# Token order, one stored copy of q and k, and where outputs are divided, in an attention and expert kernel

### Which function is being tuned?

```python
def attention(x, ...):                       # b=4, s=2048, e=256, 16 heads of 16
    q, k, v = x @ Wq.T + bq, x @ Wk.T + bk, x @ Wv.T + bv
    q_hel = einsum('bshd,hed->bshe', qh, Whel) + bhel      # 64 features a head; k_hel alike
    qn = _l2norm(q_hel.reshape(b, s, h, p, 2)).transpose(0, 2, 3, 1, 4)
    qn, kn = _scramble(qn), _scramble(kn)    # swapaxes(t, -1, -2).reshape(b, h, p, s, 2)
    helical = einsum('bhpsc,bhptc->bhst', qn, kn) / p
    dot = einsum('bshd,bthd->bhst', qh, kh) / sqrt(hd)
    attn = softmax(0.5 * dot + 0.5 * helical, axis=-1)
    out = einsum('bhst,bthd->bshd', attn, vh).reshape(b, s, e)
    return out @ Wo.T + bo

def ffn(X, ...):                             # one shared expert, 8 routed, 2 used by a token
    shared = silu(X @ sW1 + sb1) @ sW2 + sb2
    activation = sqrt(softplus(X @ routing_W.T + expert_bias))
    combine = activation kept for the two largest, 0 elsewhere
    hdn = silu(einsum('nd,edh->enh', X, rW1) + rb1)
    y = einsum('enh,ehd->end', hdn, rW2) + rb2
    return shared + einsum('ne,end->nd', combine, y)

xn = _layernorm(x)
return x + attention(xn, ...) + ffn(xn, ...)
```

### What was edited?

Tokens of a tile are loaded so that even and odd tokens lie in different blocks, and q and k are stored once, the even tokens of a batch in the first half of a row and the odd ones in the second. QE, KE and the ScalarE copies that made them go; `attention` reads its feature sources from QS and KS. The feature copies from PSUM put even and odd columns apart, and the placing DMAs write in pieces of 512 columns. At a tile's change VectorE takes all values and logits before the low halves of the first two q blocks, and ScalarE loads its table after rounding them. Outputs are divided by their sums inside `attention`, behind the work for the next heads, and stored later in the DMA queue's order; `project` loads them divided, six tiles ahead in place of three, and writes rows in the natural order.

```diff
         with nc.Block() as block:
 
             @block.sync
             def _(sp):
+                def token_rows(of, t):
+
+                    return of[bass.ds(t * TOK, TOK), :].rearrange("(g p q) e -> p q g e", g=2, q=2)
+
                 def load_x(t, j):
 
-                    sp.dma_start(x[:, j], a["x"][bass.ds(t * TOK, TOK), :].rearrange("(s p) e -> p s e", p=P)).then_inc(x_in[j], 16)
+                    sp.dma_start(x[:, j].rearrange("p (q g) e -> p q g e", q=2), token_rows(a["x"], t)).then_inc(x_in[j], 16)
 
                 def store_y(t):
                     sp.wait_ge(y_ready, 2 * t + 2)
-                    sp.dma_start(a["PART"][bass.ds(t * TOK, TOK), :].rearrange("(s p) e -> p s e", p=P), y[:, :, :]).then_inc(y_out, 16)
+                    sp.dma_start(token_rows(a["PART"], t), y[:, :, :].rearrange("p (q g) e -> p q g e", q=2)).then_inc(y_out, 16)
 
...
@@ -184,8 +185,8 @@
                             rows = dst[bass.ds(b * H + (m % 2) * 8, 8)]
                             for part, (src, ready) in enumerate(((qk_hi, qk_hi_ready), (qk_lo, qk_lo_ready))):
                                 sp.wait_ge(ready, t * 4 + m + 1)
-                                sp.dma_start(rows[:, part, :, j * TOK:(j + 1) * TOK],
-                                             src[:, m, :].bitcast(F32)).then_inc(qk_out, 16)
+                                sp.dma_start(rows[:, part].rearrange("h d (q t) -> h d q t", q=2)[:, :, :, j * TOK // 2:(j + 1) * TOK // 2],
+                                             src[:, m, :].bitcast(F32).rearrange("p (q t) -> p q t", q=2)).then_inc(qk_out, 16)
                             if m == 1:
                                 sp.wait_ge(vr_out, (t + 1) * SUB)
...
@@ -198,14 +199,6 @@
                         for k in range(2):
                             sp.dma_start(gate_b[:, k * 4:(k + 1) * 4, :],
                                          a["GS"][k * 4:(k + 1) * 4, :].rearrange("(o e) t -> o e t", o=1).broadcast_to([P, 4, TOK])).then_inc(gate_in[k], 16)
-                        for part, (tile, ready) in enumerate(((pairs_hi, pairs_hi_ready), (pairs_lo, pairs_lo_ready))):
-                            sp.wait_ge(ready, t + 1)
-                            for m in range(4):
-                                dst = a["QE"] if m < 2 else a["KE"]
-                                rows = dst[bass.ds(b * H + (m % 2) * 8, 8)]
-                                for parity in range(2):
-                                    sp.dma_start(rows[:, parity, part, :, j * TOK // 2:(j + 1) * TOK // 2],
-                                                 tile[:, m, parity, :]).then_inc(pairs_out, 16)
...
                     act.wait_ge(qk_ready, t * 4 + m + 1)
                     if m == 0:
                         wait(act, qk_out, t * QK_OUT)
-                        wait(act, pairs_hi_ready, t)
                     act.activation(qk_hi[:, m, :], ps_qk[m], ACT.Identity, bias=a["bqk_sb"][:, m:m + 1]).then_inc(qk_hi_ready, 1)
-
-                def pairs_of(t, tile, of, ready, done):
-                    act.wait_ge(ready, t * 4 + 4)
-                    for m in range(4):
-                        last_copy = act.activation(tile[:, m], of[:, m, :].bitcast(F32).rearrange("p (t o) -> p o t", o=2), ACT.Copy)
-                    last_copy.then_inc(done, 1)
 
                 def copy_gate_t(t):
                     act.wait_ge(gate_t_ready, t + 1)
@@ -308,20 +293,15 @@
                 def batch(b, first, last):
                     for j in range(TILES):
                         t = b * TILES + j
-                        act.preload_act_table_set(LN_SET)
                         round_qk(t, 0)
                         round_qk(t, 1)
+                        act.preload_act_table_set(LN_SET)
                         act.wait_ge(router_step, t * ROUTER_STEPS + 1)
                         act.activation(ex[:, :, :], absl[:, :, :], ACT.Exp, scale=-1.0).then_inc(exp_ready, 1)
                         round_qk(t, 2)
                         act.wait_ge(router_step, t * ROUTER_STEPS + 2)
                         act.activation(logs[:, :, :], one_ex[:, :, :], ACT.Ln).then_inc(log_ready, 1)
                         round_qk(t, 3)
-                        wait(act, pairs_out, t * PAIRS_OUT)
-                        if first and j == 0:
-                            act.wait_ge(w_lo_ready, 2)
-                        pairs_of(t, pairs_hi, qk_hi, qk_hi_ready, pairs_hi_ready)
-                        pairs_of(t, pairs_lo, qk_lo, qk_lo_ready, pairs_lo_ready)
...
@@ -484,8 +464,6 @@
 
                 def low_qk(t, m):
                     dve.wait_ge(qk_hi_ready, t * 4 + m + 1)
-                    if m == 0:
-                        wait(dve, pairs_lo_ready, t)
                     dve.scalar_tensor_tensor(out=qk_lo[:, m, :], in0=ps_qk[m], scalar=a["bqk_sb"][:, m:m + 1],
                                              in1=qk_hi[:, m, :].bitcast(F32), op0=ALU.add,
                                              op1=ALU.subtract).then_inc(qk_lo_ready, 1)
@@ -566,11 +544,8 @@
                             ins.then_inc(router_step, 1)
                             dve.wait_ge(router_step, t * ROUTER_STEPS + next(router))
 
-                        low_qk(t, 0)
                         wait(dve, v_out, t * 16)
-                        take_vr(t, j, 0)
-                        low_qk(t, 1)
-                        for s in range(1, SUB):
+                        for s in range(SUB):
                             take_vr(t, j, s)
                         dve.wait_ge(vr_out, (t + 1) * SUB)
 
@@ -579,6 +554,8 @@
                         if not (first and j == 0):
                             for e in range(NX - LATE_LOWS, NX):
                                 low_hid(t - 1, j - 1, e)
+                        low_qk(t, 0)
+                        low_qk(t, 1)
                         dve.wait_ge(exp_ready, t + 1)
...
@@ -716,13 +696,13 @@
             def _(sp):
                 def load_src(n, w):
 
-                    part = (a["QE"], a["KE"])[w][bass.ds(n, 1)]
+                    rows = (a["QS"], a["KS"])[w][bass.ds(n, 1)]
                     for parity in range(2):
-                        r = 3 * D * parity
+                        r, at = 3 * D * parity, parity * HALF
                         sp.dma_start(src[w][r:r + 2 * D, :].bitcast(F32),
-                                     part[:, parity].rearrange("o a d t -> (o a d) t")).then_inc(src_in[w], 16)
+                                     rows.rearrange("o a d t -> (o a d) t")[:, at:at + HALF]).then_inc(src_in[w], 16)
                         sp.dma_start(src[w][r + 2 * D:r + 3 * D, :].bitcast(F32),
-                                     part[:, parity, 0].rearrange("o d t -> (o d) t")).then_inc(src_in[w], 16)
+                                     rows[:, 0].rearrange("o d t -> (o d) t")[:, at:at + HALF]).then_inc(src_in[w], 16)
 
                 def load_hel_w(n):
                     sp.dma_start(hel_w[:, :, :].bitcast(F32),
@@ -749,8 +729,8 @@
                     sp.wait_ge(low_ready, 2 * n + w + 1)
                     for dst, tile in ((rows_a[w][s][0:HX, :], first), (rows_a[w][s][HX:P, :], second), (rows_b[w][s][0:HX, :], third)):
                         for c in range(2):
-                            sp.dma_start(dst[:, c * HALF:(c + 1) * HALF].bitcast(F32),
-                                         tile[c * HX:(c + 1) * HX, :].bitcast(F32)).then_inc(placed, 16)
+                            sp.dma_start(dst.bitcast(F32).rearrange("p (q c i) -> p q c i", q=2, c=2)[:, :, c, :],
+                                         tile[c * HX:(c + 1) * HX, :].bitcast(F32).rearrange("p (q i) -> p q i", q=2)).then_inc(placed, 16)
 
                 def load_shift(n, s):
...
@@ -800,6 +778,8 @@
                             place(n + 1, 1 - s, Q)
                             place(n + 1, 1 - s, K)
                             load_shift(n + 1, 1 - s)
+                        if not (first and s == 0):
+                            store_o(n - 1, 1 - s)
 
                 pair(0, True, False)
...
@@ -982,7 +962,8 @@
                     w, chunk, mine = HELICAL[e]
                     dve.wait_ge(hel_ready, h * NHEL + e + 1)
                     dst = (own, mate)[mine][w]
-                    dve.tensor_copy(dst[:, chunk * 512:(chunk + 1) * 512], ps_h).then_inc(hel_out, 1)
+                    dve.tensor_copy(dst[:, :].rearrange("p (q i) -> p q i", q=2)[:, :, chunk * 256:(chunk + 1) * 256],
+                                    ps_h.rearrange("p (i q) -> p q i", q=2)).then_inc(hel_out, 1)
 
                 def square_own(h, w):
...
                     wait(dve, o_stored[s], stores * 16)
-                    dve.tensor_copy(o_sb[:, s, :], ps_o).then_inc(o_ready, 1)
+                    dve.tensor_copy(o_sb[:, s, :], ps_o).then_inc(o_step, 1)
 
                 def measure(n, s):
-                    dve.wait_ge(o_ready, n + 1)
+                    dve.wait_ge(o_step, n * O_STEPS + 1)
```

(103 more changed lines are left out.)

### What does the profiler show before the change?

The page is one execution under the profiler, slowest core; times in us unless marked ns, Lnnn a source line. Parts: engine busy times, 40 slices in busy tenths (PEclk is TensorE's granted clock), DMA queues, the critical chain, the costliest instruction groups (busy, mean ns, idle before and its releaser), DMA issues. The chain is left out here.

```text
span 4005.0 us, 62953 instructions
## 1 busy us (share of the span) xinstructions
PE 3796.5 (95%) x21986; PEld 2727.0 (68%) x21986; DVE 2545.9 (64%) x3449; ACT 2651.5 (66%) x2918; POOL 110.1 (3%) x61
## 2 busy tenths in 40 slices
PE   7899998599999999999999999999999999999956
PEld 6888887366666666666666666666666666666634
DVE  6666665666666666666666666666666666666513
ACT  5555554477777777777777777777777777777720
POOL 1111211000000000000000000000000000000000
PEclk9999999799999999999999999999999999999978
DMA  6766664455444554444544554445444454455337
GB/s 208 235 205 198 192 197 153 103 111 111 109 104 109 112 112 105 104 104 108 113 108 107 110 112 105 109 108 113 108 104 104 106 113 110 105 111 111 85 106 247
DMA packets 263959, 508.35 MB, mean 127 GB/s; under 512 B 68884, under 2 KB 157746, under 8 KB 253498
## 3 DMA queue, kind: packets, MB, share of 16 engines
q1 hardware_dynamic: 255418, 498.79, 50.7%
q10 hardware_dynamic: 8448, 8.39, 0.6%
HBM read 188.40 MB, written 116.26 MB: 76 GB/s over the span
## 5 line engine op out<-in xcount | busy, mean ns | idle before, releaser
L826 ACT ACTIVATE sb_probs<-ps_attention 128x1024 f32<-128x1024 f32 x2048 | 1970.0, 1028 | 799.4 <-PE ps_attention L874 729.8
L874 PE MATMUL ps_attention<-sb_qa,sb_ka 128*128 128x512 f32 x4096 | 1302.7, 399 | 4.6 <-DMA sb_qb<-sb_shift_lo 4.6
L874 PE MATMUL ps_attention<-sb_qb,sb_kb 114*128 114x512 f32 x4096 | 1289.3, 396 | 0.0
L874 PEld LDWEIGHTS ps_attention<-sb_qa,sb_ka 128*128 128x128 f32 x4096 | 767.0, 190 | 280.6 <-issue 111.5
L886 PE MATMUL ps_attention<-sb_probs,sb_v_ones 128*32 128x512 f32 x8192 | 916.2, 593 | 0.0
L874 PEld LDWEIGHTS ps_attention<-sb_qb,sb_kb 114*128 114x128 f32 x4096 | 776.2, 189 | 180.9
L886 PEld LDWEIGHTS ps_attention<-sb_probs,sb_v_ones 128*32 128x32 f32 x8192 | 355.0, 110 | 450.6 <-issue 271.8
L1077 DVE COPY sb_o_sb<-ps_attention 128x512 f32<-128x512 f32 x64 | 44.3, 691 | 443.2 <-PE ps_attention L886 443.2
L985 DVE COPY sb_q_own<-ps_attention 128x512 f32<-128x512 f32 x128 | 88.0, 687 | 249.7 <-PE ps_attention L901 249.7
L368 PE MATMUL ps_tokens<-sb_xt_hi,sb_w_hi 128*128 128x512 f32 x416 | 173.6, 417 | 13.4 <-ACT sb_hid L299 8.4
L299 ACT ACTIVATE sb_hid<-ps_tokens,sb_b_sb 128x512 f32<-128x512 f32 x144 | 99.1, 688 | 117.5 <-PE ps_tokens L368 107.8
(11 more groups left out here) (132 smaller groups left out, 4280.4 us busy)
## 6 DMA issues: line engine op xcount, KB each, us to landing
sb_ka<-sb_k_high SPq DMA_DIRECT2D x256, 256.0 KB, 4.4
sb_gate_b<-GS SPq DMA_DIRECT2D x32, 1024.0 KB, 6.3
sb_qa<-sb_q_high SPq DMA_DIRECT2D x128, 256.0 KB, 3.5
sb_qa<-sb_q_low SPq DMA_DIRECT2D x128, 256.0 KB, 4.7
sb_qb<-sb_q_high SPq DMA_DIRECT2D x128, 256.0 KB, 5.4
sb_kb<-sb_k_low SPq DMA_DIRECT2D x128, 256.0 KB, 5.5
QE<-sb_pairs SPq DMA_DIRECT2D x128, 128.0 KB
KE<-sb_pairs SPq DMA_DIRECT2D x128, 128.0 KB
```

The source lines that it names most:

```text
L826: act.activation(probs[:, tb % GROUP, half * HALF:(half + 1) * HALF], ps_s[:, BUF[k], :], ACT.Exp, scale=0.125).then_inc(exp_done, 1)
L874: mm = pe.matmul(ps_s[:, BUF[k], c * 512:(c + 1) * 512], rows[K][s][0:depth, tb * P:(tb + 1) * P], rows[Q][s][0:depth, at:at + 512], start ...
```

### How fast was the old version?

| What | Value |
| --- | --- |
| time, median of 3 (lowest to highest) | 4006.42 us (4005.93 to 4008.66) |
| profiled execution, and its span | 4006.81 us, 4005.0 us |
| PE, DVE, ACT busy, of the span | 3796.5, 2545.9, 2651.5 us |
| mean granted TensorE clock | 0.974 |
| DMA | 508.35 MB in 263959 packets, mean 127 GB/s |
| evacuation of a head's outputs (DVE, L1077) | x64, 44.3 us busy, 691 ns each, idle before 443.2 us, ended by PE L886 |
| copies of features from PSUM (DVE, L985) | 687 and 691 ns each, 128x512 |

### What did the forecast say?

TensorE was taken to limit the head loop, which keeps its pace within a few us. Token stage 40 us and last stage 49 us less: 4006 - 40 - 49 = 3917 us, range 3888 to 3945 us.

### What happened to the run time?

New time over old: 0.9755, so faster.

| | before | after |
| --- | --- | --- |
| time, median (lowest to highest) | 4007.22 us (4005.93 to 4008.66), 4 runs | 3910.65 us (3905.92 to 3912.79), 4 runs |
| profiled execution's span | 4005.0 us | 3904.1 us |
| PE, DVE, ACT busy | 3796.5, 2545.9, 2651.5 us | 3759.5, 2823.8, 2575.6 us |
| DMA | 508.35 MB in 263959 packets | 465.28 MB in 289742 packets |

The ratio is 0.9755, with a 95% interval of 0.9742 to 0.9768: 96.6 us less by the medians. The profiled execution of after is the fastest of its four; its span is 100.9 us shorter than the one before.

A forecast was written before the change was run, and what follows sets the result against it.

The forecast's parts named there:

- the second copy's stores: Token stage: with values first, and eight ScalarE copies per tile and their stores gone, some 35 us was to go.
- The projection: Last stage: sums' round trip gone, three streams for four, last head's division added; ends about 3956, 49 us earlier.
- The head loop does not pay for the division: Head loop: 4.7 us of VectorE work per head fits 6.9 us idle; pace stays within a few us.
- a tail of 4.7 us: End of attention: the last head's division, 4.7 us, lies on the path ahead of the projection's first load.
- The forecast streams: Projection: three streams, 25.2 MB at 240 to 256 GB/s, take some 98 to 105 us.
- The token stage: Token stage: some 35 us of waiting and a few us of clock go, 40 us in all.
- the 40.2 us that TensorE waited for the logits: Token stage: 14 stops, since VectorE took the values behind a low half of q that waits for ScalarE.
- some 35 us of waiting: Token stage: part of TensorE's 40.2 us wait for logits expected to go with values first and copies and stores gone.
- a few us of clock: Token stage: granted clock, 0.96 against 1.00 in the loop, has fewer stops to fall after; a few us more.

### Why was the prediction right, and where its steps missed?

The main cause of the 96.6 us has two halves. In the token stage TensorE no longer stops for the logits at a tile's change and no longer runs at a lower clock behind such stops, and the gates' loads no longer come late behind the second copy's stores; this stage became 48.7 us shorter. The projection, bound by its transfers, moves three streams in place of four and no longer waits for the sums' round trip; it became 58.6 us shorter. The last head's division gave 5.5 us back, and the start of attention 0.9. These four add up to the 100.9 us between the two profiled executions; that of after was the fastest of its four, and the medians are 96.6 us apart. By single runs, the division done alone in the kernel before was worth 44.5 us; put back alone in the kernel after, the stores cost 24.8 us and the two orders at a tile's change 31.8 us. The forecast was 3917 us with a range of 3888 to 3945 us; the kernel took 3910.65 us against 4007.22 us.

**The head loop does not pay for the division: right.** The forecast put 4.7 us of VectorE's work per head into 6.9 us in which VectorE waited for TensorE. From the first scored block to the last evacuation both traces have 3085.67 us, and the five other kernels that divide inside attention have 3084.8 to 3086.1 us in theirs. VectorE's idle time ahead of the 64 evacuations fell from 443.2 to 141.4 us, 4.7 us per head. In the page after (busy us and mean ns of one, then the idle time before):

```profile
L1071 DVE RECIPROCAL sb_o_sum<-sb_o_sum 128x512 f32<-128x512 f32 x64 | 214.6, 3353 | 2.2
...
L1058 DVE COPY sb_o_sb<-ps_attention 128x512 f32<-128x512 f32 x64 | 44.3, 692 | 141.4 <-PE ps_attention L866 141.4
```

The reciprocal takes 4.8 times what the copy of the same shape takes. The Trainium skill, page "VectorE: DVE Perf Modes", section "First, the fixed hardware budget", says that a reciprocal is done as an iterated division on the same pipe; this trace agrees in so far as it is the one slow operation of the division's three (shuffle, reciprocal, multiply), and gives its price, 3353 ns. The copies that now put even and odd columns apart took 688 and 692 ns where the plain ones took 687 and 691. The same page of the Trainium skill, section "Mode 1× (REGULAR) — the baseline", says that this mode makes no assumptions on strides or on PSUM operands; the two traces agree in so far as the strided copy out of PSUM took the plain one's time.

**The projection: right.** The forecast took 49 us from it, net of a tail of 4.7 us. By the traces the tail grew by 5.5 us (the shuffle, 0.72 us, the reciprocal, 3.35 us, the multiply, 0.69 us, and a store that leaves later) and the stage shrank by 58.6 us, so 53.1 us net. Of the 58.6 us, 15.1 are the sums' round trip (from the weights' load to the first heads' load 15.56 us before, 3849.02 to 3864.58, and 0.46 us after), and 43.5 the streams (140.4 us before, 96.9 after). The forecast streams were 25.2 MB at 240 to 256 GB/s; the stage moved them at 263 GB/s, in 97 us. With the division done alone in the kernel before it took 3962.45 us, 44.5 us less, and the same stage took 97 to 106 us in six profiled executions; the forecast lies inside that. What it did not name as a question, whether six tiles ahead in place of three matter, came out as no: with three the kernel took 3910.4 us.

**The token stage: the size was near, the reasons were not.** The forecast took 40 us from it; it shrank by 48.7 us. Three steps missed.

First, the 40.2 us that TensorE waited for the logits were laid to VectorE's order, which puts the values behind a low half of q that waits for ScalarE; what held ScalarE was not named. It took two orders at once: VectorE took the low half of q ahead of the values, and that half waited for a ScalarE rounding which itself stood behind a table load of 1.28 us. Either order changed is enough. With VectorE's order put back in the kernel after, and the table load left behind the roundings, it took 3910.72 us, as fast as after. With VectorE's order alone changed in the kernel before, a late tile took 37.9 us, as in after. With both put back in the kernel after it took 3942.43 us, and a late tile 40.4 us in place of 37.9. So the two orders together are worth 31.8 us, and neither one has it to itself.

Second, the granted clock was given "a few us"; it was worth about 24. In one late tile of before, TensorE stood for 2.33 us, and in the 3.50 us behind it the granted clock was 0.53, that is the lower of its two levels, 1.2 GHz, nearly all of the time. The windows of before around that stop (start:end, length, busy us of PE, PEld, DVE, ACT and POOL, granted clock, DMA share, GB/s):

```profile
305.00:310.70 5.70, 5.70 (x31) 4.77 (x29) 4.51 (x8) 5.34 (x9) 0.00 (x0) 1.00 0.75 246
310.75:313.08 2.33, 0.00 (x1) 0.00 (x0) 1.21 (x4) 1.66 (x3) 0.00 (x0) 1.00 0.81 286
313.08:316.58 3.50, 3.50 (x14) 3.31 (x15) 2.08 (x8) 0.00 (x0) 0.00 (x0) 0.53 0.51 157
```

That is 3.50 x 0.47 = 1.6 us behind this stop. Not every stop was followed by a lower clock. Of the nine stops of 2.33 us in before, seven were, with 0.53 to 0.73 over the next 3.50 us, and two were not; this is one of the two:

```profile
271.39:273.72 2.33, 0.00 (x1) 0.00 (x0) 1.21 (x4) 1.66 (x3) 0.00 (x0) 1.00 0.74 262
273.72:277.22 3.50, 3.43 (x19) 2.93 (x20) 2.84 (x10) 0.25 (x2) 0.00 (x0) 1.00 0.52 154
```

All four stops of 2.9 to 5.5 us in the early tiles were, with 0.50 to 0.73, and the one of 2.0 us was not. What decides between two stops of the same length, no run here shows. Over the whole stretch from 75 us to the last token matmul, before and after:

```profile
75.00:685.00 610.00, 565.73 (x3431) 505.07 (x3429) 383.50 (x903) 331.75 (x523) 92.21 (x40) 0.96 0.63 200
```

```profile
75.00:636.00 561.00, 539.36 (x3387) 483.30 (x3386) 379.12 (x894) 264.01 (x410) 92.25 (x40) 1.00 0.52 158
```

The clock missing in before, 610 x 0.04, is some 24 us, an estimate from these rows. The Trainium skill, page "TensorE: Matmul & The Clock Gate", section "HAM oscillation — how this bites in real kernels", tells of a kernel that stops for data for about 3 to 5 us in every round and pays a share of half clock behind each stop. The rows of before agree on the slow stretch behind a stop, but here 2.33 us was enough in seven cases of nine.

Third, not all of the wait was free to take. In the kernel after TensorE waits 18.9 us in 14 stops for the gates, so the wait fell by 21.3 us and not by some 35. The two low halves, 1.40 us, now lie between the logits' absolute values and the gates, and that way took 13.3 us in one tile of after against 11.9 us before. These stops of 1.2 to 1.7 us cost no clock: the granted clock is 1.00 behind all 14. One of them, from inside it, in the windows of after:

```profile
337.50:338.80 1.30, 0.00 (x0) 0.00 (x0) 1.23 (x6) 0.00 (x0) 0.00 (x0) 1.00 0.46 108
338.90:342.40 3.50, 3.50 (x30) 3.50 (x30) 3.16 (x7) 0.59 (x1) 0.00 (x0) 1.00 0.56 196
```

So the forecast's two terms, some 35 us of waiting and a few us of clock, measured 21.3 and some 24 us: one was too large and the other too small, and that their sum came near the measured 48.7 us was in part luck.

**Missed altogether: the second copy's stores cost time in the early tiles.** The forecast named them beside the ScalarE copies and gave them no term of their own. With only the 16 stores per tile put back in the kernel after it took 3935.49 us, 24.8 us more, all of it in the early tiles and one at a batch's change, where the gates spread by DMA came late (38.8 us of VectorE's waits between 75 and 250 us against 9.3). In that stretch the DMA queue hardly waited for q and k any more: 3.0 us, against 64.6 us in after. The ScalarE copies, 4.7 us per tile of a half idle engine, are not in that number. In before this cost is not apart from the wait for the logits: four early stops for them took 2.9 to 5.5 us each, where the late ones took 2.33. By the runs the 96 us come to 44.5 us for the division (4006.95 to 3962.45), 20.0 us for the single copy (3962.45 to 3942.43), and 31.8 us for the two orders (3942.43 to 3910.65). The gains overlap, so another order of taking them would share them out in another way.

**Left open:** why a late tile takes 37.9 us both with stops of 0.9 us for the logits and with stops of 1.35 us for the gates; a kernel with the low halves behind the gates was not tried. Nor was it told apart whether the stores hurt by their bytes or by the time that issuing them takes in the queue. The single copy was not run without the division.

### What carries over to other kernels?

When one engine's wait ends on a second engine that itself stands behind a third, look at the whole chain before naming one order: here a table load of 1.28 us on ScalarE decided if a low half on VectorE stopped TensorE for 2.33 us or for 0.9, and moving either was enough. Price the short stops of TensorE at the stops and the slow clock behind them, read over the whole stretch, since here two stops of the same length could differ in what followed. A store that nobody waits for can still make a load late that everybody waits for, as 16 stores per tile did here for 24.8 us, so look at how much time the DMA queue has to spare in each stretch.

### What did the runs show that was not expected?

A stop of TensorE of 2.33 us was followed by 3.50 us at a granted clock of 0.53, and so, at 0.53 to 0.73, were six more of the nine stops of this length, while two of them and all 14 stops of 1.2 to 1.7 us for the gates left it at 1.00. The projection's stage, bound by DMA, took between 97.4 and 105.8 us in six profiled executions with the same transfers, at 262 GB/s in the fastest and 241 in the slowest, while the head loop took the same 3085.67 us before and after. The 16 stores of the second copy cost nothing in the late tiles, which took 37.9 us with and without them, and 3 to 8 us each in the early ones, where the DMA queue also had weights to store, and at one batch's change.
